# Seven products from the second unit on: a fused LoRA and mixture-of-experts kernel on one core

## The chip, the cores and the metric

One Trainium2 chip (trn2), one of its cores. The metric is the device time of one execution in microseconds (us). A kernel's time is the median over its runs. All data are float32.

## What is computed

The reference, cut to what matters:

```python
# x (8, 256, 1024), ids (8,), A and B: 8 adapters of rank 16, gate_w (1024, 8), W = expert_w (8, 1024, 1024)
Bx = einsum('bni,bri->bnr', x, B[ids])            # rank 16
h = einsum('bnr,bor->bno', Bx, A[ids])            # back to 1024
logits = einsum('bsh,he->bse', h, gate_w)
top_vals, top_idx = top_k(logits, 2)
probs = softmax(top_vals)
w_e = einsum('bsk,bske->bse', probs, one_hot(top_idx, 8))
out = x + einsum('bseo,bse->bso', einsum('bsh,eho->bseo', h, W), w_e)
```

Since `h` has rank 16, the kernel multiplies every adapter's `A` with every expert's `W` first. That gives, for each expert, a matrix `M` of 8 adapters x 16 ranks by 1024 columns. Each batch row then needs only `G` (the rank-16 `Bx` weighted by `w_e`, one block for each expert) times its adapter's `M`.

## The kernel before, in words

**Units.** The 32 MB of `W` are cut into 8 units (0 to 7); a unit is a pair of experts and one half of the output columns. A unit has four quarters of 1 MB: R11, R12, R22 and R21, where the first digit is the half of the rows that are summed over, the second the half of its columns. Each quarter is one DMA from the queue of SyncE (`load_W`, L294) into one of 7 buffers `W_sb`. A load waits until the last reader of what was in its buffer before is done.

**Products.** TensorE (PE) forms the unit's four results C11, C12, C21 and C22 (adapters of the first or second four by left or right half of the columns). A plain unit takes eight products of size one (`plain_quarter`: both halves of `A` against each quarter, 64 matmuls of 64x256). A fast unit takes seven (`product`, L662, 8 matmuls each, 56 in all) after Strassen and Winograd. It needs sums of `A` (S1 to S4, made once) and four sums T1 to T4 of the unit's quarters, which VectorE (DVE) makes in place (`subtract`, L568, 128x2048 each). P6 needs T2, P7 needs T3, P5 needs T1, P4 needs T4. P1, P3 and P2 need none. Before the change units 0 and 1 are plain and 2 to 7 are fast.

**The order in a fast unit before.** PE: P1(u), P4(u-1), P3(u), P2(u), then sums and logits (L747) and transposes of G (L757) for two batch rows, a first final product (`window` "mid"), P6, P7, P5, the products Bx (L735) and a second final product (`window` "end"). DVE: T1 after P1, in place of R11; T3; T2 after P3, in place of R22; C11; T4; the routing (`route`: top two, softmax, G) and the parts C22, C12, with C21 in the next unit.

**Chain and rows.** ScalarE (ACT) copies four partial results out of PSUM (`copy_chain`: P1, U2, P7, U4, L399). P6 adds onto P1 in the same bank, P5 onto U2, P4 onto P7, so each waits for the copy before it. It also copies the results' rows into `M_sb` (`copy_rows`): for each half `ah` of the adapters four copies of 32 partitions (L263) and four of 16 (L268). DVE may not write the next C of that half before the latter are done (`rows_copied`, in `C_part`).

**Finals.** GpSimd (POOL) copies an adapter's B (`stage_B`, L355, L358) and later an adapter's M (`M_now`, L377) to a fixed place. Before the change all eight B copies come ahead of the first M copy. Five final products (L776) lie in windows of units 5 to 7, eleven behind the last unit. DVE adds each to x (`add`, L555), and the result is stored.

**Gate's work.** `A` times `gate_w` (`AG_product`, L791), its transpose (`AG_transpose`, L799), tables on DVE (`slot_table`, `logits_table`, L468 to L493), `AG_spread` (L804) and `logits_sums` (L498). POOL's first B copy waits for it.

Of the kernel before, what the change touches and what calls it, by code (L numbers as in the profile page):

```python
# [30 lines left out]
def adaln_ffn(nc, x, ids, A, B, gate_w, W, out):  # L31
# [72 lines left out]
    def sums_at(u, name):  # L104
        return (u - FIRST_FAST) * SUMS + {"T1": 1, "T3": 2, "T2": 3, "T4": 4}[name]
# [23 lines left out]

    with ExitStack() as ctx:  # L130
# [200 lines left out]
        def _(pool):  # L331
# [33 lines left out]
            for b in range(NB):  # L365
                if b >= DUO:
                    pool.wait_ge(Bx_done, b - 1)
                stage_B(b)

            for f, (b, blk) in enumerate(finals):  # L370
# [9 lines left out]

        @block.scalar
        def _(act):
# [38 lines left out]
            copy_rows_of(0, 0)  # L421
            act.wait_ge(AG_T_done, QUADS)
            nc.scalar.copy(AG_T[:], ps_F[0][:, 0:P]).then_inc(AG_T_copied, 1)
            copy_rows_of(0, 1)
# [474 lines left out]
```

## Time and profile before

| | us |
|---|---|
| median of 3 runs | 174.61 (173.18 to 175.63) |
| profiled execution, its own time | 173.26 |
| its span, first to last instruction | 171.4 |
| PE busy in the span | 154.0 (90%) |
| DVE busy | 108.6 (63%) |
| ACT busy | 90.0 (52%) |
| POOL busy | 25.9 (15%) |

The span is shorter than the time by 1.9 us, which lie around it. PE is busy for nine tenths of the span, so what can be had from other engines is only where PE waits for them. Of each stretch one reads first when PE stands idle and for whom.

### The profile page before, as it was taken

The page shows a single profiled execution, that of the slowest core. Times are in us where ns is not written, and L with a number is a line of the kernel's source. Part 1 is how long each engine was busy: PE and PEld are TensorE (multiplying, and loading weights), DVE is VectorE, ACT ScalarE, POOL GpSimd, SP SyncE. Part 2 cuts the span into 40 slices and gives each one's busy share as a digit, 9 for nine tenths or more (in the row PEclk, how much of TensorE's full clock was granted, in tenths as well). Part 3 has the DMA queues.
Part 4 walks back from the last instruction along what each step waited for, and adds up shares of the span by engine and source line. Part 5 has one row for each costly group of instructions (what it writes and reads, how often), then busy time and mean ns, then how long its engine had stood idle before and what let it go on. Part 6 is the DMA issues. An engine that isn't in the chain of part 4 may idle for free.

```text
span 171.4 us, 3283 instructions
## 1 busy us (share of the span) xinstructions
PE 154.0 (90%) x1263; PEld 103.0 (60%) x1263; DVE 108.6 (63%) x216; ACT 90.0 (52%) x166; POOL 25.9 (15%) x46
## 2 busy tenths in 40 slices
PE   6889999996599979998999379999999979999991
PEld 6456666653365645565566255566766656778880
DVE  2040301249901996699679925349998998699773
ACT  0000495729932996399649922229951996560000
POOL 4000000010000063007200841010101020033220
PEclk9999999999879999999999858999999999999999
DMA  4999999999999995999899911899258003309986
GB/s 126 413 424 426 409 378 424 415 422 424 426 361 398 426 421 197 354 419 426 304 405 421 422 57 25 289 393 293 109 182 310 6 0 122 122 0 393 365 328 264
DMA packets 9375, 51.86 MB, mean 302 GB/s; under 512 B 1168, under 2 KB 1552, under 8 KB 4368
## 3 DMA queue, kind: packets, MB, share of 16 engines
q1 hardware_dynamic: 8208, 48.44, 71.4%
q10 hardware_dynamic: 1152, 3.21, 5.1%
q8 instruction: 10, 0.16, 0.4%
q14 instruction: 5, 0.04, 0.1%
HBM read 43.26 MB, written 8.39 MB: 301 GB/s over the span
## 4 chain that ended last, share of the span: by engine, by line
PE 62%; DVE 17%; issue 7%; DMA 4%; ACT 3%; POOL 2%; SPq 1%; POOLq 0%; DVEq 0%; ACTq 0%
PE ps_X L662 23%; DVE W_sb L568 15%; PE ps_W L662 12%; PE ps_F L776 6%; PE ps_Y L662 5%; DMA W_sb<-W_dram 4%; PE ps_B L735 4%; PE ps_Z L662 4%; DVE x_keep L555 2%; POOL B_now L355 2%; ACT M_sb L263 1%; PE ps_Z L776 1%; ACT M_sb L268 1%; PE ps_Y L776 1%; PE ps_B L776 1%
## 5 line engine op out<-in xcount | busy, mean ns | idle before, releaser
L568 DVE TENSOR_TENSOR W_sb<-W_sb 128x2048 f32<-128x2048 f32 x24 | 55.3, 2306 | 8.4 <-PE ps_X L662 7.6
L263 ACT COPY M_sb<-C_sb 32x512 f32<-32x512 f32 x60 | 37.0, 616 | 3.9 <-DVE C_sb L622 2.1
L268 ACT COPY M_sb<-C_sb 16x512 f32<-16x512 f32 x60 | 37.0, 616 | 1.0
L662 PE MATMUL ps_X<-W_sb,S 128*64 128x256 f32 x192 | 24.1, 394 | 6.2 <-DVE W_sb L568 6.2
L355 POOL COPY B_now<-B_sb 128x128 f32 x8 | 10.6, 1325 | 82.9 <-PE ps_L L747 49.0
L662 PEld LDWEIGHTS ps_X<-W_sb,S 128*64 128x64 f32 x192 | 13.3, 140 | 15.2 <-DVE W_sb L568 7.8
L662 PE MATMUL ps_X<-W_sb,A_T 128*64 128x256 f32 x160 | 21.5, 385 | 0.8 <-DMA W_sb<-W_dram 0.4
L662 PE MATMUL ps_Y<-W_sb,A_T 128*64 128x256 f32 x160 | 21.2, 381 | 1.0 <-DMA W_sb<-W_dram 1.0
L662 PE MATMUL ps_W<-W_sb,A_T 128*64 128x256 f32 x160 | 21.0, 379 | 0.0
L776 PE MATMUL ps_F<-GT,M_now 128*128 128x256 f32 x64 | 17.2, 417 | 4.1 <-POOL M_now L377 4.1
L377 POOL COPY M_now<-M_sb 128x512 f32 x16 | 10.6, 667 | 55.5 <-PE ps_F L776 38.5
L776 PEld LDWEIGHTS ps_F<-GT,M_now 128*128 128x128 f32 x64 | 12.8, 207 | 7.0 <-POOL M_now L377 4.4
L662 PEld LDWEIGHTS ps_Y<-W_sb,A_T 128*64 128x64 f32 x160 | 11.2, 137 | 7.4 <-DMA W_sb<-W_dram 1.9
L662 PEld LDWEIGHTS ps_X<-W_sb,A_T 128*64 128x64 f32 x160 | 10.7, 136 | 8.3 <-issue 2.9
L662 PEld LDWEIGHTS ps_W<-W_sb,A_T 128*64 128x64 f32 x160 | 11.5, 137 | 5.8
L555 DVE TENSOR_TENSOR x_keep<-x_keep,ps_F 128x512 f32<-128x512 f32 x16 | 10.5, 681 | 4.7 <-PE ps_F L776 4.6
L662 PE MATMUL ps_W<-W_sb,S 128*64 128x256 f32 x96 | 12.3, 403 | 0.0
L399 ACT COPY U_sb<-ps_X 128x256 f32<-128x256 f32 x12 | 4.5, 372 | 14.5 <-PE ps_X L662 14.3
L662 PE MATMUL ps_Z<-W_sb,S 128*64 128x256 f32 x96 | 11.4, 380 | 0.0
L263 ACT ACT_TABLE_LOAD x1 | 1.3, 1283 | 17.5 <-DVE C_sb L622 17.5
L662 PEld LDWEIGHTS ps_W<-W_sb,S 128*64 128x64 f32 x96 | 7.5, 149 | 4.2 <-issue 1.1
L662 PE MATMUL ps_Z<-W_sb,A_T 128*64 128x256 f32 x64 | 9.7, 379 | 0.0
(92 smaller groups left out, 138.0 us busy)
## 6 DMA issues: line engine op xcount, KB each, us to landing
W_sb<-W_dram SPq DMA_DIRECT2D x31, 1024.0 KB, 10.2
x_keep<-x_dram SPq DMA_DIRECT2D x8, 1024.0 KB, 11.5
out_dram<-x_keep SPq DMA_DIRECT2D x10, 512.0 KB, 3.4
out_dram<-x_keep ACTq DMA_DIRECT2D x5, 512.0 KB, 3.1
W_sb<-W_dram SPq DMA_DIRECT2D x2, 256.0 KB, 4.2
W_sb<-W_dram SPq DMA_DIRECT2D x1, 512.0 KB, 5.5
B_sb<-B_dram SPq DMA_DIRECT2D x1, 512.0 KB, 20.1
A_T<-A_dram ACTq DMA_DIRECT2D x2, 160.0 KB, 4.4
```

Source lines behind the costliest of these rows:

```text
L263: last = copy(*rows_from(1 - odd, u, ah, j))
L268: last = copy(*first_rows_from(odd, u, ah, j))
L355: nc.gpsimd.tensor_copy(B_now[b % 2][:, :, 0:R], B_sb[:, bass.ds(adapters[b], 1), :].rearrange("p a (c r) -> p (a c) r", r=R)).then_inc(B_ ...
L377: nc.gpsimd.tensor_copy(M_now[f % 2][:], M_sb[:, bass.ds(adapters[b] + blk * NA, 1), :].rearrange("p a n -> p (a n)")).then_inc(M_staged, 1)
L399: nc.scalar.copy(tile[:], acc[:, 0:N]).then_inc(chain_copied, 1)
L555: nc.vector.tensor_tensor(v, v, final_banks[f][j][:], ALU.add).then_inc(F_added, 1)
L568: nc.vector.tensor_tensor(out, a, b, ALU.subtract).then_inc(W_sums, 1)
L662: return nc.tensor.matmul(acc[e * T:(e + 1) * T, 0:N], lhs[:, e:e + FOUR, :].rearrange("p a r -> p (a r)"), W_sb[buffer_of[u, q]][:, k, e, ...
L735: part = nc.tensor.matmul(ps_B[n * Q:(n + 1) * Q, q * S:(q + 1) * S], B_now[q][:, c, :], x_keep[:, b, c, :], start=(c < QUADS), stop=(c >= ...
L776: part = nc.tensor.matmul(final_banks[f][cc // 2][:, (cc % 2) * S:(cc % 2 + 1) * S], M_now[f % 2][:, cc * P:(cc + 1) * P], GT[:, b, :], st ...
```

## The change

- Only unit 0 is plain (`PLAIN_UNITS = 1`); units 1 to 7 take seven products. `X_FROM = 2` keeps the batch rows' work in the units in which it was.
- PE's order in a fast unit is P3, P1, P2, ..., P6, P7, P5, ..., P4: P4 is the unit's last product and no longer stands in the next unit.
- T1 (R12 - R11) is written over R12 and waits only for the two loads. It is made in the unit before. T2 follows after P3, then T3 = T2 - R11 over R11 after P1. So P7 reads R11 and P5 reads R12, and the buffers are given back in the order R22, R11, R12, R21.
- ACT copies a half's rows in two pieces with the chain's copies between them, and the softmax's `exps` comes ahead of U4.
- Gate's product, transpose and spread lie between unit 1's products, and its tables on DVE lie behind unit 1's T sums.
- Unit 1's R21 is loaded ahead of gate_w, ids and B.
- POOL copies M for finals 0 and 1 ahead of the B of batch rows 6 and 7.

```diff
-PLAIN_UNITS = 2
+PLAIN_UNITS = 1
+X_FROM = 2
...
-            products += [(u, "P1")] + ([(u - 1, "P4")] if fast(u - 1) else [])
-            products += [(u, "P3"), (u, "P2"), (u, "P6"), (u, "P7"), (u, "P5")]
-    products.append((LAST, "P4"))
+            products += [(u, p) for p in ("P3", "P1", "P2", "P6", "P7", "P5", "P4")]
...
-        released += [(u, q) for q in ((R22, R12, R11, R21) if fast(u) else (R11, R12, R22, R21))]
+        released += [(u, q) for q in ((R22, R11, R12, R21) if fast(u) else (R11, R12, R22, R21))]
...
-    last_reader = {R11: "P5", R12: "P7", R22: "P6", R21: "P4"}
+    last_reader = {R11: "P7", R12: "P5", R22: "P6", R21: "P4"}
...
             for q in (R11, R12, R22):
                 load_W(1, q)
+            load_W(1, R21)
             sp.dma_start(gate_sb[:].rearrange("p k e -> p (k e)"), gate_w).then_inc(gate_landed, DMA)
...
-            load_W(1, R21)
...
+            for b in range(0, NB - DUO, DUO):
+                stage_duo(b)
+            for f in range(2):
+                stage_M(f)
+            stage_duo(NB - DUO)
+            for f in range(2, len(finals)):
+                stage_M(f)
...
+                whole_rows(u - 1, 0)
                 copy_chain(u, "P1")
-                copy_rows_of(u - 1, 0)
-                copy_rows_of(u - 1, 1)
+                first_rows(u - 1, 0)
+                whole_rows(u - 1, 1)
                 copy_chain(u, "U2")
+                if u == FIRST_FAST:
+                    act.wait_ge(AG_T_done, QUADS)
+                    nc.scalar.copy(AG_T[:], ps_F[0][:, 0:P]).then_inc(AG_T_copied, 1)
+                first_rows(u - 1, 1)
                 if g_duo(u) is not None:
                     for d in range(DUO):
                         copy_GT(g_duo(u) + d)
                 store_final(u - 1, "end")
                 copy_chain(u, "P7")
-                copy_chain(u, "U4")
                 if sums_duo(u) is not None:
                     exps(sums_duo(u))
+                copy_chain(u, "U4")
...
             def sum_T1(u):
 
+                W_here(u, R11)
                 W_here(u, R12)
+                subtract(W_of(u, R12), W_of(u, R12), W_of(u, R11))
+
+            def sum_T2(u):
+
+                W_here(u, R22)
+                dve.wait_ge(product_done, done_at[u, "P3"])
+                dve.wait_ge(W_sums, sums_at(u, "T1"))
+                subtract(W_of(u, R22), W_of(u, R22), W_of(u, R12))
+
+            def sum_T3(u):
+
                 dve.wait_ge(product_done, done_at[u, "P1"])
-                subtract(W_of(u, R11), W_of(u, R12), W_of(u, R11))
...
+                dve.wait_ge(W_sums, sums_at(u, "T2"))
+                subtract(W_of(u, R11), W_of(u, R22), W_of(u, R11))
...
+                sum_T2(u)
                 sum_T3(u)
-                sum_T2(u)
                 part_C11(u)
                 sum_T4(u)
                 add_window(u, "mid")
                 if sums_duo(u) is not None:
                     route(sums_duo(u))
...
+                elif u < LAST:
+                    sum_T1(u + 1)
+                parts_C22_C12(u)
+                if sums_duo(u) is not None and u < LAST:
+                    sum_T1(u + 1)
+                add_window(u, "end")
...
             for u in range(FIRST_FAST, UNITS):
+                product_P3(u)
                 product_P1(u)
-                if fast(u - 1):
-                    product_P4(u - 1)
-                product_P3(u)
                 product_P2(u)
+                if u == FIRST_FAST:
+                    AG_product()
```

The order of instructions shows it in three places. The first is PE behind unit 0, where line L662 before and L682 after are the products. Before, the last rows of unit 1 (plain, two products side by side into two banks) and unit 2, which is P1, P3, P2, P6, P7, P5, the Bx products, then P1 of unit 3 and P4 of unit 2:

```order
L662 MATMUL ps_W<-W_sb,A_T 64x256 x2
L804 MATMUL ps_F<-AG_own,fold 128x64
L662 MATMUL ps_X<-W_sb,A_T 64x256 x8
L662 MATMUL ps_Z<-W_sb,S 64x256 x8
L662 MATMUL ps_Y<-W_sb,A_T 64x256 x8
L662 MATMUL ps_X<-W_sb,S 64x256 x8
L662 MATMUL ps_W<-W_sb,S 64x256 x8
L662 MATMUL ps_X<-W_sb,S 64x256 x8
L735 MATMUL ps_B<-x_keep,B_now 32x256 x16
L662 MATMUL ps_X<-W_sb,A_T 64x256 x8
L662 MATMUL ps_W<-W_sb,A_T 64x256 x8
```

After, the end of unit 0 and all of unit 1, which is P3, P1, P2, gate's product (L812), P6, P7, P5, its transpose (L820), P4 and the spread (L825):

```order
L682 MATMUL ps_W<-W_sb,A_T 64x256 x2
L682 MATMUL ps_Z<-W_sb,S 64x256 x8
L682 MATMUL ps_X<-W_sb,A_T 64x256 x8
L682 MATMUL ps_Y<-W_sb,A_T 64x256 x8
L812 MATMUL ps_F<-A_T,gate_sb 32x128 x8
L682 MATMUL ps_X<-W_sb,S 64x256 x8
L682 MATMUL ps_W<-W_sb,S 64x256 x8
L682 MATMUL ps_X<-W_sb,S 64x256 x8
L820 MATMUL ps_F<-ident,AG_T 128x128
L682 MATMUL ps_W<-W_sb,A_T 64x256 x8
L825 MATMUL ps_F<-AG_own,fold 128x64
```

P4 has moved behind P5 of its own unit, and unit 1 has 56 product matmuls where it had 64.

The second place is DVE around unit 3. Before, the last row of unit 2's first block is T4; then come C22 and C12 of unit 2, T1 of unit 3, C21 of unit 2, T3 and T2 (the x2), C11 and T4:

```order
L568 TENSOR_TENSOR W_sb<-W_sb 128x2048
L602 TENSOR_TENSOR C_sb<-P_sb,U_sb 128x256
L602 TENSOR_TENSOR C_sb<-ps_Z,U_sb 128x256
L568 TENSOR_TENSOR W_sb<-W_sb 128x2048
L602 TENSOR_TENSOR C_sb<-ps_W,U_sb 128x256
L568 TENSOR_TENSOR W_sb<-W_sb 128x2048 x2
L602 TENSOR_TENSOR C_sb<-ps_Y,P_sb 128x256
L568 TENSOR_TENSOR W_sb<-W_sb 128x2048
```

After, T2 and T3 of unit 2 (x2), C11, T4 of unit 2 and T1 of unit 3 (x2), C22, C12 and C21 of unit 2, then T2 and T3 of unit 3:

```order
L583 TENSOR_TENSOR W_sb<-W_sb 128x2048 x2
L617 TENSOR_TENSOR C_sb<-ps_Y,P_sb 128x256
L583 TENSOR_TENSOR W_sb<-W_sb 128x2048 x2
L617 TENSOR_TENSOR C_sb<-P_sb,U_sb 128x256
L617 TENSOR_TENSOR C_sb<-ps_Z,U_sb 128x256
L617 TENSOR_TENSOR C_sb<-ps_W,U_sb 128x256
L583 TENSOR_TENSOR W_sb<-W_sb 128x2048 x2
```

Of the three sums that stood between P1 and P6 only two are left there, and T2, which P6 reads, is the first of them.

The third place is POOL, at the copies for batch rows 6 and 7 (the rows named ISA are register work). After:

```order
L359 COPY sums_now<-sums 128x24
L380 ISA
L380 COPY M_now<-M_sb 128x512
L380 ISA
L380 COPY M_now<-M_sb 128x512
L356 ISA
L356 COPY B_now<-B_sb 128x8x16
```

The two M copies stand ahead of the last pair of B copies; before they came behind it.

## Rows read from the trace of the kernel before

**Rows 1.** The waits: engine and line, waited for: us, times, longest.

```profile
PE ps_X L662 <- DVE W_sb L568: 6.2, 5, 2.8
```

**Rows 2.** PE's timeline to 50 us: start, us, line, operation, idle before.

```profile
20.18 0.60 PE L662 MATMUL ps_Y<-W_sb,A_T 128*64 128x256 f32 x4
...
27.19 0.64 PE L791 MATMUL ps_F<-A_T,gate_sb 128*32 128x128 f32 x16
...
35.60 1.95 PE L662 MATMUL ps_X<-W_sb,A_T 128*64 128x256 f32 x16
...
40.05 1.95 PE L662 MATMUL ps_Y<-W_sb,A_T 128*64 128x256 f32 x16 [0.53 <-DMA W_sb<-W_dram]
44.83 2.71 PE L662 MATMUL ps_X<-W_sb,S 128*64 128x256 f32 x16 [2.83 <-DVE W_sb L568]
47.32 2.87 PE L662 MATMUL ps_W<-W_sb,S 128*64 128x256 f32 x16
50.02 1.90 PE L662 MATMUL ps_X<-W_sb,S 128*64 128x256 f32 x16
```

**Rows 3.** PE's timeline from 60 us on.

```profile
63.08 1.95 PE L662 MATMUL ps_X<-W_sb,S 128*64 128x256 f32 x16 [1.24 <-DVE W_sb L568]
64.86 1.90 PE L662 MATMUL ps_W<-W_sb,S 128*64 128x256 f32 x16
...
99.83 3.78 PE L776 MATMUL ps_F<-GT,M_now 128*128 128x256 f32 x8 [4.15 <-POOL M_now L377]
103.55 2.10 PE L662 MATMUL ps_X<-W_sb,S 128*64 128x256 f32 x16
...
110.89 1.99 PE L776 MATMUL ps_F<-GT,M_now 128*128 128x256 f32 x8
112.81 1.95 PE L662 MATMUL ps_X<-W_sb,A_T 128*64 128x256 f32 x16
...
148.25 1.13 PE L776 MATMUL ps_B<-GT,M_now 128*128 128x256 f32 x4
```

**Rows 4.** Windows: stretch, us, busy PE, PEld, DVE, ACT, POOL, granted clock, DMA share, GB/s.

```profile
97.00:104.00 7.00, 4.17 (x12) 2.85 (x14) 2.96 (x3) 2.54 (x5) 3.55 (x5) 0.51 0.31 130
```

**Rows 5.** Line L294, the loads issued from 5.4 to 6.1 us: unit 1's R12 and R22.

```profile
L294 SPq DMA_DIRECT2D W_sb<-W_dram x2: 446/536/626, 5.4 to 6.0; - x2
...
DMA to landing us min/median/max: 16.5/17.5/18.4
```

**Rows 6.** ACT's timeline: the exponentials, four row copies, two GT copies.

```profile
69.07 0.21 ACT L409 ACTIVATE exp_gap<-gap 128x4 f32<-128x4 f32 x1
...
80.40 2.50 ACT L268 COPY M_sb<-C_sb 16x512 f32<-16x512 f32 x4
82.92 0.37 ACT L399 COPY U_sb<-ps_X 128x256 f32<-128x256 f32 x1
83.19 0.66 ACT L413 COPY GT<-ps_B 128x256 f32<-128x256 f32 x2
```

**Rows 7.** DVE's timeline: two table steps, three T sums, C12.

```profile
26.91 0.22 DVE L472 TENSOR_TENSOR slot_expert<-slot_expert,count_up 128x64 f32<-128x64 f32 x1
...
33.67 0.18 DVE L492 TENSOR_REDUCE AG<-ps_F 128x8 f32<-128x32 f32 x1
...
37.69 7.08 DVE L568 TENSOR_TENSOR W_sb<-W_sb 128x2048 f32<-128x2048 f32 x3 [1.37 <-PE ps_X L662]
...
71.56 0.42 DVE L602 TENSOR_TENSOR C_sb<-ps_Z,U_sb 128x256 f32<-128x256 f32 x1
```

**Rows 8.** POOL's timeline: B copies alone and beside DVE's sums, and two M copies.

```profile
36.59 0.29 POOL L355 COPY B_now<-B_sb 128x128 f32 x1 [33.83 <-DVE sums L498]
...
96.64 2.44 POOL L355 COPY B_now<-B_sb 128x128 f32 x1
...
99.17 1.16 POOL L377 COPY M_now<-M_sb 128x512 f32 x2
```

More of the change, by code:

```diff
@@ L104, in sums_at @@
     def sums_at(u, name):
[L105 removed]
+        return (u - FIRST_FAST) * SUMS + {"T1": 1, "T2": 2, "T3": 3, "T4": 4}[name]
     def part_at(u, name):
@@ L255, in first_rows_from, with copy_whole_rows @@
             return (M_sb[Q * i:Q * i + R, u // SLOTS * NA + FOUR * ah + a, :], C_sb[Q * quad:Q * quad + R, ah, :])
-        def copy_rows(engine, copy, copied, before, u, ah, parities):
+        def copy_whole_rows(engine, copy, copied, u, ah, parities):
             for name in (("C11", "C12") if ah == 0 else ("C21", "C22")):
@@ L264, in copy_rows, with copy_first_rows @@
             last.then_inc(copied, 1)
+        def copy_first_rows(engine, copy, copied, before, u, ah, parities):
             engine.wait_ge(copied, before + 2 * ah + 1)
@@ L364, in _, with stage_duo, stage_M @@
             pool.wait_ge(sums_made, 2)
[L365 to L370, printed above, removed]
+            def stage_duo(b):
+                for d in range(DUO):
+                    if b >= DUO:
+                        pool.wait_ge(Bx_done, b + d - 1)
+                    stage_B(b + d)
+            def stage_M(f):
+                b, blk = finals[f]
                 if f == 0 or blk != finals[f - 1][1]:
@@ L384, in _, with whole_rows, first_rows @@
             load_A(act, 1, A_FIRST, HALF)
-            def copy_rows_of(u, ah):
-                parities = range(1) if u == LAST else range(2)
-                copy_rows(act, nc.scalar.copy, rows_copied, u * ROW_STEPS, u, ah, parities)
+            def whole_rows(u, ah):
+                copy_whole_rows(act, nc.scalar.copy, rows_copied, u, ah, range(1) if u == LAST else range(2))
+            def first_rows(u, ah):
+                copy_first_rows(act, nc.scalar.copy, rows_copied, u * ROW_STEPS, u, ah, range(1) if u == LAST else range(2))
             def copy_chain(u, name):
@@ L419, in store_final @@
                     store(act, f)
[L421 to L424, printed above, removed]
             for u in range(FIRST_FAST, UNITS):
@@ L437, in _ @@
                 copy_chain(u, "P7")
-                copy_chain(u, "U4")
                 if sums_duo(u) is not None:
                     exps(sums_duo(u))
+                copy_chain(u, "U4")
                 store_final(u, "mid")
-            copy_rows_of(LAST, 0)
-            copy_rows_of(LAST, 1)
+            for ah in range(2):
+                whole_rows(LAST, ah)
+                first_rows(LAST, ah)
             act.wait_ge(F_added, 2 * OUTSIDE[-1] + 2)
@@ L626, in _ @@
                 plain_parts(u, 1)
-                if u == 1:
-                    logits_table()
+                if u == FIRST_FAST - 1:
+                    sum_T1(FIRST_FAST)
                 plain_parts(u, 0)
-                if u == 0:
-                    slot_table()
-            logits_sums()
             for u in range(FIRST_FAST, UNITS):
-                if fast(u - 1):
-                    parts_C22_C12(u - 1)
-                sum_T1(u)
-                if fast(u - 1):
-                    part_C21(u - 1)
-                add_window(u - 1, "end")
+                sum_T2(u)
                 sum_T3(u)
-                sum_T2(u)
                 part_C11(u)
@@ L646, in _ @@
                     route(sums_duo(u))
-            parts_C22_C12(LAST)
-            copy_rows(dve, nc.vector.tensor_copy, last_rows, 0, LAST, 0, range(1, 2))
-            part_C21(LAST)
-            copy_rows(dve, nc.vector.tensor_copy, last_rows, 0, LAST, 1, range(1, 2))
+                elif u < LAST:
[5 more added lines that the diff above has]
+                if u == FIRST_FAST:
+                    slot_table()
+                    logits_table()
+                if u < LAST:
+                    part_C21(u)
+                if u == FIRST_FAST:
+                    logits_sums()
+            for ah in range(2):
+                if ah == 1:
+                    part_C21(LAST)
+                copy_whole_rows(dve, nc.vector.tensor_copy, last_rows, LAST, ah, range(1, 2))
+                copy_first_rows(dve, nc.vector.tensor_copy, last_rows, 0, LAST, ah, range(1, 2))
             for f in OUTSIDE:
@@ L712, in product_P7 @@
             def product_P7(u):
+                pe.wait_ge(W_sums, sums_at(u, "T3"))
                 pe.wait_ge(part_made, part_at(u - 1, "C21"))
-                product(u, "P7", ps_W, lambda k: S3[:, k], R12)
+                product(u, "P7", ps_W, lambda k: S3[:, k], R11)
             def product_P5(u):
                 pe.wait_ge(chain_copied, chain_at(u, "U2"))
-                product(u, "P5", ps_X, lambda k: S1[:, k], R11, start=False)
+                product(u, "P5", ps_X, lambda k: S1[:, k], R12, start=False)
             def product_P4(u):
@@ L824, in _ @@
             plain_quarter(0, R21)
-            here(1, R11)
-            pe.wait_ge(part_made, part_at(0, "C22"))
-            plain_quarter(1, R11)
-            here(1, R12)
-            pe.wait_ge(part_made, part_at(0, "C21"))
-            plain_quarter(1, R12)
-            AG_product()
-            here(1, R22)
-            plain_quarter(1, R22)
-            AG_transpose()
-            here(1, R21)
-            plain_quarter(1, R21)
-            AG_spread()
             for u in range(FIRST_FAST, UNITS):
+                product_P3(u)
                 product_P1(u)
-                if fast(u - 1):
-                    product_P4(u - 1)
-                product_P3(u)
                 product_P2(u)
+                if u == FIRST_FAST:
+                    AG_product()
                 if sums_duo(u) is not None:
@@ L859, in _ @@
                 window(u, "end")
-            product_P4(LAST)
+                if u == FIRST_FAST:
+                    AG_transpose()
+                product_P4(u)
+                if u == FIRST_FAST:
+                    AG_spread()
             for f in OUTSIDE:
```

21 lines of the change are left out of this document (6 added, 15 removed).

## The prediction, on record before the changed kernel ran

> **What bounds the kernel now.** I read the page's busy times first. PE is busy 90% of the span, so the second reading is PE's own timeline: where does it stand idle, and for whom? The reader is to see two kinds of gaps. In each fast unit P6 waits for DVE's T sums. The list of waits has five such, 6.2 us together, and the longest, 2.83, is in unit 2 [rows 1, 2]: P1 ends, then T1, T3 and T2 follow one another on DVE (7.08 for the three, from 37.69 [rows 7]) before P6 may start at 44.83. The other kind is one gap of 4.15 before the first final product, which waits for POOL's copy of M [rows 3]. There is 0.53 more for a load [rows 2]. So PE is idle 10.9 us between unit 1's start at 20.18 and the end of the last P4 at 148.25 [rows 2, 3].
>
> Third, the clock. P6 behind the gap of 2.83 took 2.49 from start to the next start, P7 2.70, where the undisturbed ones take 1.78 (63.08 to 64.86) [rows 2, 3]. The first final product took 3.72 (99.83 to 103.55) where a later one takes 1.92 (110.89 to 112.81) [rows 3], in a stretch of granted clock 0.51, that is 1.2 GHz for all but a little of it [rows 4]. So each of the two long gaps also had slow products behind it: 0.71 + 0.92 = 1.6 us and 1.8 us.
>
> The loads are early from unit 3 on, since PE waits for none after 40.05.
>
> **What goes.** (a) Unit 1 takes 15.42 us now (20.18 to 35.60 [rows 2]). Seven products at 1.78 are 12.5; gate's own product, transpose and spread are about 1.3 (the first of them 0.64 [rows 2]; the other two, two small matmuls, taken as 0.7 together, an estimate from it). 13.8 instead of 15.4: 1.6 us gone.
> (b) The T waits of units 2 to 7, 6.2. T1 is made in the unit before, T2 starts when P3, the first product, is done. P3 ends 1.8 after the unit's start, one sum is 7.08/3 = 2.36, so P6 may start at 4.2. Its place on PE is behind three products, at 5.3. P7's T3 is done at 6.5 and P7's place is at 7.1. Both are covered, by 1.1 and 0.6; in units where DVE ends the unit before late by 1.2 (below), sums and logits lie ahead of P6 and give the cover back.
> (c) The wait for M, 4.15: POOL's two M copies need only unit 3's rows, which ACT ends in unit 4, some 10 us before the first final, and they no longer stand behind the B copies, which take 2.44 beside DVE's sums [rows 8].
> (d) The load, 0.53: P2 of unit 2 will come at about 45, its R21 now lands at 40.05 and has 5 us to spare.
> (e) The slow products behind the two gaps, 1.6 + 1.8 = 3.4.
> Together 1.6 + 6.2 + 4.15 + 0.53 + 3.4 = 15.9 us.
>
> **What comes.** (f) P3 is now the first product of unit 1, and it reads R22, the third load of the unit. That load was issued at 6.0 and took 18.4 us: it lands at 24.4 [rows 5]. Nothing in the change moves it forward. PE ends unit 0 at 20.18 [rows 2], so it stands idle 4.3 us where it now goes straight on. Bounds: 1.7 (R12's landing at 21.9, 16.5 us after 5.4 [rows 5], if R22 came as early) and 6.4 (R22 most of one load's spacing of 2.5 later). I take 4.3.
> (g) That gap is as long as the one of 4.15 in which the clock fell, so I expect the granted clock at 1.2 GHz in P3 and P1. Bounds 0 (no fall) and 3.4 (both falls' loss together); nearest is the first fall, which also hit two products: 1.6.
> The Trainium skill bears on this: TensorE: Matmul & The Clock Gate, section on the HAM clock gate, says that the throttled clock is the default and that only activity releases it. By that rule unit 1 begins slow whatever the gap's cause, and (g) stands; the two falls in this trace agree [rows 3, 4].
> (h) The chain on ACT in unit 1. T1 of unit 1 stands ahead of C11 and C21 of unit 0 on DVE. It starts at R12's landing at 21.9, so C11 is there, and ACT begins the rows, at 21.9 + 2.36 + 0.35 = 24.6; then it has, in order: four copies (2.5), P1, eight copies (2.53 each four with the step to the next), U2, AG_T, four copies, P7, U4 [rows 6]. P1 is done at 24.4 + 2 x 1.78 + 1.6 = about 29.7. Then P1's copy 30.1, rows 32.6 and 35.2, U2 35.6, AG_T 35.9, rows 38.4, P7's copy 38.8. PE goes on with P2 (31.5), gate's product (32.1), P6 and P7 (35.6), P5 (37.4), the transpose (37.7). So P4 waits until 38.8: 1.1 us. It ends at 40.6. U4's copy ends at 39.2, C22 and C12 need 0.75 (0.42 each, overlapping [rows 7]): 39.95; then six table steps of 0.2 each with their waits [rows 7], to 41.3. The spread stands behind them on PE: 0.7 more. Unit 2 starts at 41.75. Bounds for the two waits: 0.4 and 3.8 (a whole four rows' copy more, with P7's copy). I take 1.8.
> (i) In unit 2 no sums and logits lie ahead of P6. U2's copy comes 0.4 + 2 x 2.53 + 0.4 = 5.9 after P1's end, P5's place is 5.3 after it: 0.55. Bounds 0 and 1.
> (j) Routing. Exponentials stand behind P7's copy; from their start to C12's end it is 2.9 (69.07 to 71.98 [rows 6, 7]). In unit 3 that gives C12 at 17.3 - 2.0 = 15.3 after the unit's start, while PE's own work is 15.25 with the Bx products. The next P3 needs C12's bank: 0.1. In unit 4 the GT copies (0.66 [rows 6]) stand behind the second piece of rows and the Bx products wait for them: 0.6. Bounds together 0 and 2.5. I take 0.7.
> (k) Unit 7: P4 waits for P7's copy behind GT's: 0.45. Bounds 0 and 1.
> The four T sums more of unit 1 (9.4 us on DVE) lie beside loads and PE's gap and are in (f) to (h). What stands behind the new waits on DVE: T1(u+1) ahead of C22 and C12 in units 1 and 2 waits for loads. Unit 3's R12 is the fourth load behind the one at 40.05, so it lands at 40.05 + 4 x 2.5 = about 50, and DVE gets there at about 51: no wait.
> Loads: R21 of the next unit is issued only when T4 is done, and everything behind it on the queue with it. In unit 3 that is at about 66, and PE wants R21 at 76. Covered by several us.
> The tail behind the last P4 (148.25 to 171.4, 23.2 us) stays: P5 to C12 and rows of ACT end in time for the fourth outside final as before.
> Together 4.3 + 1.6 + 1.8 + 0.55 + 0.7 + 0.45 = 9.4 us.
>
> **Sum.** 15.9 - 9.4 = 6.5 us. The span goes from 171.4 to 164.9 and the profiled execution's time from 173.26 to 166.8. The median of the runs was 174.61, 0.8% above the profiled one, so the new median could as well be 168. I leave the number at 166.8, since laying out the units one after the other gave 0.6 us less than the sum.
>
> **The rivals.**
> 1. The gap in unit 1 costs less: the clock doesn't fall, or R22 lands earlier. For it: in the gap of 1.24 before 63.08 the products behind kept 1.78 [rows 3]. Against it: 4.3 is over three times that. 166.8 - 1.6 = 165.2.
> 2. ACT sets the pace. Its order is a chain with hardly any slack: row copies of 10.1 us a unit and four or five others. For it: (h), (i) and (j) show ties within 0.1 to 0.6. Each 0.5 us late in units 1 to 4 shows in full on PE, and in unit 1 the gaps of 1.1 and 0.7 may bring another slow stretch of 1.6. Against it: units 5 and 6 have two final products each of 1.92 as slack. 166.8 + 2.0 + 0.6 to 1.6 = about 169.8.
> 3. POOL's last B copies are late. From 92 on they lie beside DVE's sums, at 2.44 instead of 0.29 [rows 8]; if all four were like that, 9.8 us behind the logits of unit 5, the Bx products there would wait 2 us. 168.8.
> The Trainium skill, SBUF — State Buffer, section on the two separate sides, has GpSimd and a VectorE instruction with two SBUF inputs take turns by an exclusive lock held for the whole instruction. By that rule any of POOL's copies may cost a sum's length; the 2.44 against a sum's 2.36 agrees [rows 7, 8].
> 4. The M copies gain nothing: the last rows of unit 3 come so late on ACT that the first final waits as now. That gives back 4.15 + 1.8 = 6: 172.8. Against it: rows and final are half a unit apart.
> 5. Slower: the load queue. R21's load, held by T4, holds back all five behind it. Six loads of 1 MB in a unit (two are x) take 14.9 us at the spacing of the landings, 2.5 [rows 5], and the unit takes some 16. If the queue ran dry for 4.5 us in each of units 3, 4 and 5 (an estimate: not quite two loads' spacing from a late issue to its landing), each would take 19.4 instead of 16: 10 us, 177. It decides once the queue is empty for over 1.2 us a unit, and beats the gain from about 3.5 on. Against it: at T4's end two loads, R12 and R22, should still be under way.
>
> **How the numbers follow.** Forecast 0.52, rival 1 0.12, rival 2 0.20, rival 3 0.05, rival 4 0.06, rival 5 0.05. What a measurement of this kernel can tell from no change is about 2%, 3.5 us: under 171.1 is faster. The forecast and rivals 1 to 3 are under it, 0.89, less 0.02 for rival 2 with all its parts: 0.87. Within 2%: rival 4 and that, 0.08. Slower: rival 5, 0.05. The range: down to rival 1 with (h) at its lower bound, 165.2 - 1.4 = 163.8; up over rival 2 to 171.0.
>
> **What would show it.** In the changed trace: PE idle from 20.2 to about 24.4 with a load as the cause and a granted clock near one half just behind it; P6 waiting for DVE nowhere over 0.3; the first final without a wait for M; P4 of unit 1 waiting for ACT about 1; the last P4 ending at 141 to 142. It would be wrong if PE waits for loads in units 3 to 6, if the clock falls a second time, or if ACT's copies of U2 come over 1 us late in most units.

## The result

The changed kernel takes 166.81 us (median of 4 runs, 165.81 to 166.92). The kernel before took 173.9 beside it (172.94 to 175.63). The ratio is 0.9605, 95% interval 0.953 to 0.968. A ratio in this document is taken over the undisturbed runs of both kernels, so it can differ a little from the quotient of their medians. The profiled execution took 166.92 with a span of 165.1, against 173.26 and 171.4.

Busy times of the changed kernel, from the page of its profile:

```profile
PE 151.6 (92%) x1247; PEld 103.6 (63%) x1247; DVE 117.5 (71%) x220; ACT 90.3 (55%) x170; POOL 24.6 (15%) x46
```

PE has 16 instructions fewer than before. DVE has four T sums more, 9 us of work.

PE's timeline, the stretches that answer to [rows 2, 3]; columns are start, us, line, operation, idle before. Line L682 is the products, L797 the finals, L756 the Bx products:

```profile
24.19 3.68 PE L682 MATMUL ps_Z<-W_sb,S 128*64 128x256 f32 x16 [3.65 <-DMA W_sb<-W_dram]
27.66 2.96 PE L682 MATMUL ps_X<-W_sb,A_T 128*64 128x256 f32 x16
30.45 1.89 PE L682 MATMUL ps_Y<-W_sb,A_T 128*64 128x256 f32 x16
...
39.48 1.95 PE L682 MATMUL ps_W<-W_sb,A_T 128*64 128x256 f32 x16 [0.83 <-ACT P_sb L412]
41.83 0.41 PE L825 MATMUL ps_F<-AG_own,fold 128*128 128x64 f32 x2 [0.40 <-DVE AG_own L508]
42.16 1.95 PE L682 MATMUL ps_Z<-W_sb,S 128*64 128x256 f32 x16
...
47.39 1.90 PE L682 MATMUL ps_X<-W_sb,S 128*64 128x256 f32 x16
...
51.78 1.95 PE L682 MATMUL ps_X<-W_sb,S 128*64 128x256 f32 x16 [0.77 <-ACT U_sb L412]
...
85.66 1.93 PE L756 MATMUL ps_B<-x_keep,B_now 128*32 128x256 f32 x32 [0.66 <-ACT GT L426]
...
95.96 1.89 PE L797 MATMUL ps_F<-GT,M_now 128*128 128x256 f32 x8
...
103.38 1.93 PE L756 MATMUL ps_B<-x_keep,B_now 128*32 128x256 f32 x32 [0.19 <-ACT GT L426]
...
124.68 1.95 PE L682 MATMUL ps_W<-W_sb,A_T 128*64 128x256 f32 x16
126.78 1.95 PE L682 MATMUL ps_Z<-W_sb,S 128*64 128x256 f32 x16
...
140.43 1.95 PE L682 MATMUL ps_W<-W_sb,A_T 128*64 128x256 f32 x16 [0.61 <-ACT P_sb L412]
142.31 1.13 PE L797 MATMUL ps_B<-GT,M_now 128*128 128x256 f32 x4
```

The reader is to see what is gone: no P6 waits for DVE (47.39 is P6 of unit 2, with no idle before it), and the first final, at 95.96, goes straight on. And what came: P3 of unit 1 waits 3.65 for its load, and it and P1 behind it took 3.47 and 2.79 from start to next start, against 1.82 for P2. The other gaps that the view marks are ScalarE's, but for the 0.40 at 41.83: there the gate's small product waits for tables on DVE, which stand behind C22 and C12, and these wait for ScalarE's copy of U4. The window of those two products, columns as in [rows 4]:

```profile
24.10:31.00 6.90, 6.81 (x38) 3.96 (x40) 3.21 (x4) 2.77 (x5) 0.00 (x0) 0.59 0.99 398
```

A granted clock of 0.59 is 1.2 GHz for most of the stretch. The load itself took as long as in the kernel before, 18.5 us to its landing (18.4 in [rows 5]); it was issued at 5.6, 0.4 earlier.

POOL's timeline, which answers to [rows 8]: the M copies stand ahead of unit 5's B copies and are done 10 us before the final that reads them.

```profile
85.00 1.17 POOL L380 COPY M_now<-M_sb 128x512 f32 x2 [2.40 <-ACT M_sb L269]
95.37 0.80 POOL L356 COPY B_now<-B_sb 128x128 f32 x1 [9.20 <-PE ps_L L768]
```

### The profile page after: what moved, and what is told of

The parts are those of the page before. It is cut to its first block, busy times and chain, and to the rows that moved or that the text cites. A ratio compares the mean times of both kernels' runs of the same rounds, so it can differ in the third digit from the quotient of the medians.

```text
span 165.1 us, 3272 instructions
## 1 busy us (share of the span) xinstructions
PE 151.6 (92%) x1247; PEld 103.6 (63%) x1247; DVE 117.5 (71%) x220; ACT 90.3 (55%) x170; POOL 24.6 (15%) x46
## 3 DMA queue, kind: packets, MB, share of 16 engines
q10 hardware_dynamic: 1152, 3.21, 5.1%
## 4 chain that ended last, share of the span: by engine, by line
PE 58%; ACT 17%; DMA 11%; issue 6%; DVE 3%; SPq 3%; ACTq 0%; DVEq 0%
PE ps_X L682 15%; DMA W_sb<-W_dram 11%; ACT M_sb L269 9%; PE ps_Z L682 9%; PE ps_F L797 7%; PE ps_W L682 7%; PE ps_B L756 5%; ACT M_sb L262 4%; PE ps_Y L682 4%; PE ps_L L768 2%; PE ps_B L797 2%; PE ps_Y L797 2%; PE ps_X L797 2%; PE ps_L L797 2%; ACT GT L426 2%
## 5 line engine op out<-in xcount | busy, mean ns | idle before, releaser
L583 DVE TENSOR_TENSOR W_sb<-W_sb 128x2048 f32<-128x2048 f32 x28 | 64.0, 2293 | 12.1 <-issue 4.1
L682 PE MATMUL ps_X<-W_sb,S 128*64 128x256 f32 x224 | 27.0, 383 | 0.8 <-ACT U_sb L412 0.8
L682 PEld LDWEIGHTS ps_X<-W_sb,S 128*64 128x64 f32 x224 | 15.4, 137 | 9.9 <-ACT U_sb L412 1.6
L682 PE MATMUL ps_W<-W_sb,A_T 128*64 128x256 f32 x144 | 18.6, 385 | 1.4 <-ACT P_sb L412 1.4
L682 PE MATMUL ps_X<-W_sb,A_T 128*64 128x256 f32 x144 | 19.3, 397 | 0.5 <-DMA W_sb<-W_dram 0.5
L682 PE MATMUL ps_Y<-W_sb,A_T 128*64 128x256 f32 x144 | 18.7, 387 | 0.6 <-DMA A_T<-A_dram 0.3
L682 PE MATMUL ps_Z<-W_sb,S 128*64 128x256 f32 x112 | 15.2, 419 | 3.9 <-DMA W_sb<-W_dram 3.7
L356 POOL COPY B_now<-B_sb 128x128 f32 x8 | 6.2, 776 | 81.2 <-PE ps_L L768 41.1
L682 PEld LDWEIGHTS ps_W<-W_sb,A_T 128*64 128x64 f32 x144 | 10.4, 139 | 7.9 <-issue 3.3
L797 PE MATMUL ps_F<-GT,M_now 128*128 128x256 f32 x64 | 15.3, 382 | 0.0
L682 PEld LDWEIGHTS ps_X<-W_sb,A_T 128*64 128x64 f32 x144 | 11.3, 145 | 6.3 <-issue 1.3
L682 PEld LDWEIGHTS ps_Z<-W_sb,S 128*64 128x64 f32 x112 | 8.7, 149 | 9.1 <-DMA W_sb<-W_dram 4.1
L682 PEld LDWEIGHTS ps_Y<-W_sb,A_T 128*64 128x64 f32 x144 | 10.8, 139 | 5.7 <-issue 0.7
L682 PE MATMUL ps_W<-W_sb,S 128*64 128x256 f32 x112 | 13.3, 379 | 0.0
L797 PEld LDWEIGHTS ps_F<-GT,M_now 128*128 128x128 f32 x64 | 11.8, 190 | 2.2 <-issue 0.8
L412 ACT COPY P_sb<-ps_X 128x256 f32<-128x256 f32 x7 | 2.6, 373 | 16.7 <-PE ps_X L682 16.7
L682 PEld LDWEIGHTS ps_W<-W_sb,S 128*64 128x64 f32 x112 | 8.0, 137 | 4.0
```

The lines of the kernel that those rows point to most:

```text
L356: nc.gpsimd.tensor_copy(B_now[b % 2][:, :, 0:R], B_sb[:, bass.ds(adapters[b], 1), :].rearrange("p a (c r) -> p (a c) r", r=R)).then_inc(B_ ...
L412: nc.scalar.copy(tile[:], acc[:, 0:N]).then_inc(chain_copied, 1)
L583: nc.vector.tensor_tensor(out, a, b, ALU.subtract).then_inc(W_sums, 1)
L682: return nc.tensor.matmul(acc[e * T:(e + 1) * T, 0:N], lhs[:, e:e + FOUR, :].rearrange("p a r -> p (a r)"), W_sb[buffer_of[u, q]][:, k, e, ...
L797: part = nc.tensor.matmul(final_banks[f][cc // 2][:, (cc % 2) * S:(cc % 2 + 1) * S], M_now[f % 2][:, cc * P:(cc + 1) * P], GT[:, b, :], st ...
```

## The experiments

The question is what each part is worth, since the prediction only made one sum of them. Ratios are to the kernel before, run beside each.

| kernel | M copies | unit order and T1 | unit 1 | median us | ratio, 95% |
|---|---|---|---|---|---|
| before | behind B | old | plain | 173.0 | 1 |
| M ahead alone | ahead | old | plain | 166.76 | 0.9595 (0.953 to 0.966) |
| changed, M behind | behind | new | seven | 171.84 | 0.997 (0.993 to 1.001) |
| changed | ahead | new | seven | 166.81 | 0.9605 (0.953 to 0.968) |
| changed, unit 1 plain | ahead | new | plain | 162.58 | 0.938 (0.934 to 0.942) |

### POOL's M copies, each way

The kernel before with only this:

```diff
             for b in range(NB):
+                if b == NB - DUO:
+                    for f in range(2):
+                        stage_M(f)
                 if b >= DUO:
                     pool.wait_ge(Bx_done, b - 1)
                 stage_B(b)
```

> The kernel before, with the two M copies ahead of the last two B copies and nothing else changed. Theory (the gap costs its 4.15 us and the slow product behind it 1.8): 6 us less than before, 168. Rival (only the gap itself comes back): 4 us less. Third: the B copies, now behind the M copies, hold up the Bx products of unit 5, and it is under 3.

Measured: 166.76, 6.2 us less: the theory with the slow product in it. Its one profiled execution (169.49) had further clock falls (below), so only the order is read from it here: the first final has no wait. PE's timeline:

```profile
97.72 0.63 PE L763 MATMUL ps_B<-ident,G 128*128 128x128 f32 x4
98.19 1.89 PE L782 MATMUL ps_F<-GT,M_now 128*128 128x256 f32 x8
```

The changed kernel with POOL's old order:

```diff
-            for b in range(0, NB - DUO, DUO):
+            for b in range(0, NB, DUO):
                 stage_duo(b)
-            for f in range(2):
-                stage_M(f)
-            stage_duo(NB - DUO)
-            for f in range(2, len(finals)):
+            for f in range(len(finals)):
                 stage_M(f)
```

> The changed kernel, with POOL's order of before: all B copies, then the M copies. Theory: the first final product, at 95.96 now, waits until about 99.5 for M, and has a slow stretch behind it: 3.5 + 1.8 = about 5 us more, 172. Rival (PE's new order has by itself given POOL the time): under 1 us more.

Measured: 171.84, 5.0 us more than 166.81. PE's timeline has the wait back. The final product behind it took 3.03 from start to next start and P6 2.31 (101.14 to 103.45), against 1.83 and 1.78 undisturbed: 1.2 + 0.5 = 1.7 us of slow clock, and 3.24 + 1.7 is the 5 us.

```profile
98.11 3.10 PE L794 MATMUL ps_F<-GT,M_now 128*128 128x256 f32 x8 [3.24 <-POOL M_now L380]
101.14 2.48 PE L679 MATMUL ps_X<-W_sb,S 128*64 128x256 f32 x16
```

So all the rest of the change together is worth 0.3% (0.993 to 1.001): as much as nothing. The 4% of the change are this one. That "nothing" is the sum of two parts of opposite sign, as the next experiment shows.

### Unit 1 plain again

The changed kernel with `PLAIN_UNITS = 2`, the two sets of banks and gate's work in unit 1 as before, and

```diff
+            logits_sums()
+            sum_T1(FIRST_FAST)
             for u in range(FIRST_FAST, UNITS):
                 sum_T2(u)
```

> The changed kernel with unit 1 plain again (eight products, gate's work between them, T1 of unit 2 behind them on VectorE); all else of the change stays. Theory (seven products in unit 1 save 1.6 us of products and cost 3.65 + 2.7 + 0.8 + 0.4 us of gap, clock and waits for ScalarE): unit 2's P3 starts at about 37.6, when its R22 lands, in place of 42.16, and the time is 4 to 5 us less, about 162.5. Rival (a product fewer is what counts): 1.7 us more, 168.5.

Measured: 162.58 (162.56 to 162.63), 4.2 us less than with seven products in unit 1. PE's timeline:

```profile
35.68 0.43 PE L827 MATMUL ps_F<-AG_own,fold 128*128 128x64 f32 x2
37.35 1.95 PE L684 MATMUL ps_Z<-W_sb,S 128*64 128x256 f32 x16 [1.24 <-DMA W_sb<-W_dram]
```

Unit 2 begins at 37.35, on its load, in place of 42.16: 4.8 us earlier. What that kernel does better than the one with M ahead alone is all the rest of the change, the new order of the units above all: 166.76 to 162.58, another 4.2 us. The traces give nearly the same, 3.9. P6's waits (6.2), the load's 0.53 and the 1.6 of slow clock behind the longest wait are gone, 8.3 together; what came are waits of 1.24 for the load, 0.77, 0.66, 0.19 and 0.61 for ScalarE's copies and 0.9 for C12 in three units, 4.4 together. Which of the edits in the new order carries how much was not tried apart, but for the two below that were worth nothing that shows in the time (T1 a unit ahead, `exps` ahead of U4). The two parts of 4.2 cancel in the changed kernel. The granted clock is 1.000 over this whole span.

### Why unit 1 loses: the clock

The changed kernel, with `warm(14)` ahead of P3 of unit 1: 14 products of the identity with itself.

> The changed kernel with 14 idle products (128x128, the identity with itself, into a bank that is not in use yet) on PE between unit 0 and P3 of unit 1, where PE stands idle for 3.65 us. They take some 3 us at the full clock. Theory (the 2.7 us that P3 and P1 lose are the clock's fall after the gap, and P1's end is what ScalarE's chain of unit 1 starts from): P3 and P1 take 1.8 each, everything behind comes 2.7 earlier, about 164.1. Rival (the two products are slow for their operands' sake, or the chain doesn't hang on P1): within 0.5 us of 166.8.

Measured: 164.29 (ratio 0.950, 0.944 to 0.956), 2.5 less. PE's timeline: the gap is filled, P3 and P1 take 1.77 and 1.73, and everything behind moves, the wait of P4 for ScalarE with it.

```profile
20.31 3.39 PE L804 MATMUL ps_F<-ident 128*128 128x128 f32 x28
24.30 1.95 PE L682 MATMUL ps_Z<-W_sb,S 128*64 128x256 f32 x16 [0.59 <-DMA W_sb<-W_dram]
26.07 1.90 PE L682 MATMUL ps_X<-W_sb,A_T 128*64 128x256 f32 x16
27.80 1.90 PE L682 MATMUL ps_Y<-W_sb,A_T 128*64 128x256 f32 x16
...
36.83 1.95 PE L682 MATMUL ps_W<-W_sb,A_T 128*64 128x256 f32 x16 [0.83 <-ACT P_sb L412]
```

Work that computes nothing gained 2.5 us, so the price (g) was the clock's.

How large that price is depends on the execution. Three other kernels here have unit 1 as the changed kernel has it, with nearly the same gap (3.79 with M behind, 3.92 with T1 in its unit, 3.76 with `exps` behind U4), and in their profiles P3 alone was slow: 3.21, 3.27 and 3.31 from start to next start, with P1 behind it back at 1.72 or 1.73. That is 1.4 to 1.5 us and not 2.7. PE's timeline of the second:

```profile
24.17 3.44 PE L677 MATMUL ps_Z<-W_sb,S 128*64 128x256 f32 x16 [3.92 <-DMA W_sb<-W_dram]
27.44 1.89 PE L677 MATMUL ps_X<-W_sb,A_T 128*64 128x256 f32 x16
```

The granted clock of the whole span tells the two apart: 0.979 where both products were slow, 0.989 and 0.988 in the profiles of the second and third of these, whose only slow product was P3. Of the changed kernel's four runs three have 0.979 and take 166.73 to 166.92; the fourth has 0.990 and takes 165.81. So its median is that of the costlier kind, and against the cheaper kind filling the gap is worth 1.5 us.

### Why unit 1 loses: the gap

The changed kernel with R22 of unit 1 loaded first:

```diff
-            for q in (R11, R12, R22):
+            for q in (R22, R11, R12):
                 load_W(1, q)
```

> The changed kernel, with unit 1's R22 loaded ahead of its R11 and R12. Theory PE (the gap of 3.65 us before P3 of unit 1 and the 2.7 us of slow clock behind it are what unit 1 costs): P3 starts at 20.5, the clock stays up, 4 to 6 us less than 166.8. Theory ACT (unit 1 is paced by ScalarE's chain of row copies, which starts with C11 of unit 0; that part now stands behind T1, and T1 waits for R12, which lands 2.4 us later than before): P3 starts at 20.5 too, but the last copy ahead of P4, P7's, moves from 39.0 to about 38.3, and the time falls by under 1.5 us.

Measured: 165.52 (0.9545, 0.950 to 0.959), 1.3 less. P3 went straight on at 20.70 and P1 at 22.42. PE's timeline shows where the gap went:

```profile
27.52 3.35 PE L682 MATMUL ps_Y<-W_sb,A_T 128*64 128x256 f32 x16 [3.20 <-DVE C_sb L637]
```

P2 waits for C11 of unit 0 and has the slow clock behind it. DVE's and ScalarE's timelines say why: T1 stands ahead of C11 on DVE and waits for R12, now the third load.

```profile
24.75 2.29 DVE L583 TENSOR_TENSOR W_sb<-W_sb 128x2048 f32<-128x2048 f32 x1 [6.51 <-DMA W_sb<-W_dram]
26.96 0.42 DVE L637 COPY C_sb<-ps_Y 128x256 f32<-128x256 f32 x1
```

```profile
27.41 2.50 ACT L262 COPY M_sb<-C_sb 32x512 f32<-32x512 f32 x4 [8.13 <-DVE C_sb L637]
...
38.08 0.36 ACT L412 COPY P_sb<-ps_W 128x256 f32<-128x256 f32 x1
```

P7's copy, which P4 waits for, was expected at about 38.3 and came at 38.08. Theory ACT holds. But most of the 1.3 is the clock: one product was slow here, P2, where two were in the changed kernel's profile. The changed kernel's run at 0.990 took 165.81, and against that this edit gained 0.3.

The same with T1 of unit 1 behind those copies:

```diff
-                if u == FIRST_FAST - 1:
-                    sum_T1(FIRST_FAST)
                 plain_parts(u, 0)
+                if u == FIRST_FAST - 1:
+                    sum_T1(FIRST_FAST)
```

> The kernel with unit 1's R22 loaded first, and T1 of unit 1 behind C11 and C21 of unit 0 on VectorE instead of ahead of them. In the run without the latter P2 of unit 1 waited for C11, which stood behind T1 and its load, and ScalarE began its rows at 27.4. Theory ACT: with C11 at 21 the rows begin at about 21.3, P1's copy comes at 24.2, P2 waits for its own load (R21, about 27), P4 starts near 35 in place of 39.5: 4 us less than 166.8, about 163. Rival (loads and not ScalarE set unit 1): under 1.5 us less, as without this edit.

Measured: 164.30 (0.950, 0.944 to 0.956), 2.5 less, not 4: between the two theories. ScalarE did begin at 20.89 and P4 started at 35.57, as expected. But then PE's timeline has a longer wait, of the small gate product ahead of unit 2:

```profile
27.04 1.95 PE L682 MATMUL ps_Y<-W_sb,A_T 128*64 128x256 f32 x16 [3.10 <-DMA W_sb<-W_dram]
28.91 0.64 PE L812 MATMUL ps_F<-A_T,gate_sb 128*32 128x128 f32 x16
...
35.57 1.95 PE L682 MATMUL ps_W<-W_sb,A_T 128*64 128x256 f32 x16
39.24 0.41 PE L825 MATMUL ps_F<-AG_own,fold 128*128 128x64 f32 x2 [1.73 <-DVE AG_own L508]
```

Its tables stand on DVE behind T1 of unit 2, which stands behind a load:

```profile
34.84 2.29 DVE L583 TENSOR_TENSOR W_sb<-W_sb 128x2048 f32<-128x2048 f32 x1 [0.66 <-DMA W_sb<-W_dram]
```

I had left this out: the wait is 1.73 where it was 0.40, so 1.3 of the missing 1.5 us. P2 waited 3.10 for its load and kept its pace all the same (1.87 to the next start, granted clock 1.00). Unit 2 began at 39.57, as it did when the gap was filled (39.51), and the two kernels take the same time, 164.30 and 164.29. Its R22 had landed at 37.2, so up to 2.4 us more were to be had there; unit 1 plain, where unit 2 starts at 37.35, had most of them.

### T1 in the unit before

The changed kernel with T1 at the start of its own unit:

```diff
             for u in range(FIRST_FAST, UNITS):
+                sum_T1(u)
                 sum_T2(u)
...
-                elif u < LAST:
-                    sum_T1(u + 1)
                 parts_C22_C12(u)
-                if sums_duo(u) is not None and u < LAST:
-                    sum_T1(u + 1)
```

> The changed kernel with T1 made at the start of its own unit, right ahead of T2, and not in the unit before. Theory (the waits of P6 went because T2 comes second and T1 waits for no product; P6's place, 5.3 us into the unit, is late enough for both sums): P6 waits nowhere over 0.5, P7 0.3 in unit 2, 0 to 0.8 us more than 166.8. Rival (T1 in the unit before is what removed the waits): one sum, 2.3 us, comes into each of six units, less the cover of 1.1: 1.2 each, 7 us more.

Measured: 166.37 (165.67 to 167.09), no difference from 166.81: the two runs at a granted clock of 0.979 took 167.09 and 166.8, the two at 0.989 165.67 and 165.94. One wait came, of P7 in unit 2, and it came out of P5's wait for ScalarE behind it (0.21 in place of 0.77):

```profile
48.35 1.95 PE L677 MATMUL ps_W<-W_sb,S 128*64 128x256 f32 x16 [0.34 <-DVE W_sb L583]
50.51 1.95 PE L677 MATMUL ps_X<-W_sb,S 128*64 128x256 f32 x16 [0.21 <-ACT U_sb L412]
```

So the rival falls. That T1 is ahead by a unit gains nothing. What took the waits of P6 away is what this kernel keeps: T1 waits for no product, since it is written over R12, and T2 comes second and hangs on PE's first product. The two were not tried apart.

### ScalarE's order

The changed kernel with `exps` behind U4's copy:

```diff
-                if sums_duo(u) is not None:
-                    exps(sums_duo(u))
                 copy_chain(u, "U4")
+                if sums_duo(u) is not None:
+                    exps(sums_duo(u))
```

> The changed kernel with the softmax's exponentials behind the copy U4 again, as before the change. Theory (routing ends 2.9 us after them, and the next unit's P3 waits for C12 behind routing): in units 3 to 6 U4's copy needs P5's end only, which in the changed kernel lies before or within 0.1 us of P7's copy, since ScalarE is late; so the exponentials move by 0.4 us at most, and each of the four next P3 starts up to 0.3 later: 0.3 to 1 us more than 166.8. Rival (that edit bought a full product, 1.8 us, in each of four units): over 3 us more.

Measured: 166.39 (166.01 to 166.83). The rival falls. My 0.3 to 1 us more isn't seen in the median, but it is in the trace: from P4's start to the next P3's it is 2.29 and 2.36 (units 4 and 7) instead of 2.01 and 2.10, 0.54 more together. The median hides it because all four runs have the cheaper fall of the clock (0.987 to 0.990), three of the changed kernel's four the costlier one (0.979); against its run at 0.990, 165.81, this kernel takes 0.6 more.

### A version that beats both

Unit 1 plain, and ScalarE's GT copies ahead of the rows' second piece:

```diff
-                first_rows(u - 1, 1)
                 if g_duo(u) is not None:
                     for d in range(DUO):
                         copy_GT(g_duo(u) + d)
+                first_rows(u - 1, 1)
```

> The version with unit 1 plain (162.58), with ScalarE's GT copies ahead of the second piece of rows. Theory: the waits of the Bx products for the GT copies, 0.66 in unit 4 and 0.19 in unit 5, go and nothing takes their place: 161.7. Rival (the row copies delayed by 0.65 hold up P7's copy and C12 as much): 162.6.

Measured: 162.03 (161.79 to 162.54; 0.9375, 0.931 to 0.944), 0.5 less than 162.58. Both waits for GT are gone, one of 0.23 for C12 came instead, of P3 of unit 5: between the two, nearer the theory.

The same with unit 2's R22 loaded ahead of its R11 and R12 (in the loop of loads, `if u == 2: load_W(u, R22)` first):

> The version of 162.03 (unit 1 plain, GT copies ahead of the rows' second piece) with unit 2's R22 loaded ahead of its R11 and R12. Theory: P3 of unit 2, which waits 1.43 us for that load, goes straight on; T1 then waits for R12 at about 37.2 and P6 for T2 by up to 0.4, which lies inside the 0.77 that P5 waits for ScalarE's U2, a chain that starts with P1's end: 1.0 to 1.3 us less, 160.9. Rival (as with unit 1's R22 first, the wait comes back whole at the next thing that needs R12): 162.0.

Measured: 162.03 (0.936, 0.932 to 0.940): the rival's number. PE's timeline:

```profile
35.73 1.95 PE L687 MATMUL ps_Z<-W_sb,S 128*64 128x256 f32 x16
...
42.02 1.95 PE L687 MATMUL ps_X<-W_sb,S 128*64 128x256 f32 x16 [0.44 <-DVE W_sb L589]
44.41 1.95 PE L687 MATMUL ps_W<-W_sb,S 128*64 128x256 f32 x16 [0.45 <-DVE W_sb L589]
46.19 1.90 PE L687 MATMUL ps_X<-W_sb,S 128*64 128x256 f32 x16
...
52.73 1.95 PE L687 MATMUL ps_Z<-W_sb,S 128*64 128x256 f32 x16 [0.90 <-DVE C_sb L623]
```

P3 of unit 2 went straight on at 35.73, P2 waited 0.22 for its load, P6 and P7 waited for 0.44 and 0.45 inside P5's old wait, as the theory had it, and P5 came at 46.19. All of it was given back at P3 of unit 3, at 52.73: without the edit that product started at 52.77. It waits for C12, which stands on DVE behind T1 of unit 3, and that waits for its load. DVE's timeline:

```profile
49.62 2.29 DVE L589 TENSOR_TENSOR W_sb<-W_sb 128x2048 f32<-128x2048 f32 x1 [2.73 <-DMA W_sb<-W_dram]
51.83 0.42 DVE L623 TENSOR_TENSOR C_sb<-P_sb,U_sb 128x256 f32<-128x256 f32 x1
```

Without the edit it is 49.66, with 3.07 of idle. So in this version the loads set when unit 3 starts: what PE gained ahead of it was not kept.

## Why the prediction came out as it did

The sum and the median agree, 166.8 and 166.81, but not all of its terms do, and that they agree to 0.01 is luck. The way is as forecast: what goes and what comes are the waits that the prediction names, and the clock falls where it said. Had the clock cost in these runs what it cost in the three kernels with the same gap, the time would have been some 1.2 us less.

- **(a) to (e), what goes.** P6's waits, the wait for M and the load's 0.53 are gone as forecast. Of (c) and the second fall in (e), 5.95 together, the experiments measured 6.2 and 5.0. That fall was a little more than the 1.8: the final took 3.72 where the one in its place takes 1.83 now (95.96 to 97.79), and P6 behind it 1.93 (103.55 to 105.48 [rows 3]) where 1.78 is undisturbed, 2.0 together.
- **(b), its reason.** The step names two: T1 in the unit before, and T2 right behind P3. The first isn't needed (T1 back in its unit: no difference).
- **(f) the gap.** 4.3 forecast, 3.65 measured. The step's own numbers give 4.2 (24.4 less 20.18). P3 started at 24.19, 0.2 earlier, and the last four matmuls of unit 0 started at 19.94, 0.2 later than before (19.75). The remaining 0.2 is counting: the profile counts idle time from the modelled end of a matmul, 0.6 after its start, while the next one can start 0.43 after it.
- **(g) the clock.** The mechanism was right and the size was off. 1.6 forecast, from the products behind the gap of 2.83; measured (3.47 - 1.78) + (2.79 - 1.78) = 2.7 in the profile, and 2.5 in the time when the gap was filled. In the three kernels with the same gap it was 1.4 to 1.5, near the forecast. So one number was not to be had here, only a range, 1.4 to 2.7, inside the bounds of 0 and 3.4 that the step had. The step also had unit 1 begin slow whatever the gap's cause; behind the wait of 3.10 (R22 first, T1 behind) no product was slow.
- **(h) ScalarE in unit 1.** 1.8 forecast; 0.83 + 0.40 = 1.2 measured. Unit 2 began at 42.16 where 41.75 was forecast, and at 40.88 to 40.97 in the three kernels with one slow product.
- **(i), (j), (k).** 0.55, 0.7 and 0.45 forecast; 0.77, 0.23 + 0.66 + 0.19 = 1.1 and 0.61 measured. Missed: P3 of unit 7 waits for C12 too. 124.68 to 126.78 is 2.10, 0.3 over a product. I had taken units 5 and 6 as covered by their finals. DVE's and POOL's timelines of the changed kernel show that routing's last four instructions took 1.31 there, against 0.90 in units 3 to 5, with POOL's M copy beside them:

```profile
124.65 1.31 DVE L559 TENSOR_TENSOR G<-Bx,w_e 128x128 f32<-128x128 f32 x4
```

```profile
124.92 0.70 POOL L380 COPY M_now<-M_sb 128x512 f32 x1 [6.14 <-PE ps_F L797]
```

In the kernel before it is 1.31 at that place too, with a copy at 130.87 beside it. Whether the copy lengthens them wasn't tried alone.

So what came is 3.65 + 2.7 + 1.2 + 0.77 + 1.1 + 0.61 + 0.3 = 10.3 instead of 9.4. The span fell by 6.3 where 6.5 was forecast, so what went must be 16.6 instead of 15.9. About 0.6 of the 0.7 can be placed. The tail behind the last P4, which was to stay, is 22.8 (142.31 to 165.1) where it was 23.15, 0.35 less, and the fall in (e) was 2.0 and not 1.8. Of the 0.9 too little and the 0.7 too little one hid the other.

What the sum hid: (a) against (f), (g) and (h). Its own numbers, 1.6 against 7.7, said that seven products in unit 1 lose 6 us, and the text didn't draw that conclusion. Measured is 4.2. Most of the difference is that unit 2 can't begin before 37.35: with unit 1 plain it waits 1.24 for its load, and P3 of unit 3 some 0.4 for C12.

The rivals: 1 (165.2) didn't happen, the clock did fall; what the fall cost varied, as above. 2 (ScalarE sets the pace) is right in kind, since all gaps of the changed kernel but the one for the load are ScalarE's or hang on its copies, but they add to 4.0 where the forecast had 3.5 for them already, and rival 2 some 3 more. 3 and 4 didn't happen: the Bx products of unit 5, at 103.38, waited 0.19 and that for ScalarE's GT, and the M copies were done 10 us ahead of the final. The two B copies there took 0.80 and 0.29, not 2.44. 5 didn't: PE waits for no load behind unit 1.

## What to carry to other kernels

Make one sum for each part of a change that can stand alone, and look whether one has the wrong sign: here one reordering of copies on the idlest engine was worth the whole gain, the new order of the units with all that goes with it another 4.2 us, and seven products in unit 1, the part in the title, took those 4.2 back. Fewer matmuls gained nothing in a stretch that is bound by loads, and there the order of the first products must follow the order of the loads. When a wait is removed near a chain that is bound by loads, look one unit on, where it comes back: three experiments here (R22 first, twice, and T1 behind) got PE on earlier and were paid in part or none. And where the clock falls in some executions more than in others, compare runs of equal granted clock: here a difference of 1.2 us between two kinds of executions made up most of a gain of 1.3 in the medians (R22 first) and hid a loss of 0.5 (`exps`).
